# Edge sums of a graph network: even and odd edge tiles in the two column halves of the array

### What is the reference?

```python
idx_dst = edge_index[1]
sums = segment_sum(edge_feats, idx_dst, num_segments=n_nodes)      # 206250 x 128 -> nodes x 128
counts = segment_sum(ones(edges), idx_dst, num_segments=n_nodes)
mean_edge = sums / maximum(counts, 1.0)[:, None]
out = concatenate([node_feats, mean_edge, global_feats[batch]], axis=1)
h = einsum('ni,oi->no', out, W)
x = x + softplus(h) - log(2)
# layer 2: attention over the same edges; h rows gathered by src, softmax over each dst,
# aggregate, project, relu, add to x
```

### What was edited?

The 0/1 matrices are stored 64 columns wide, of which the last 8 stay zero. The products of even tiles go to partitions 0 to 63 of PSUM, those of odd tiles to 64 to 127, each half an accumulation of its own (7 and 6 tiles). ScalarE copies all 128 partitions. In place of the transpose, one product with a constant 128x56 matrix of two stacked identities adds the two halves and turns the sum.

```diff
-        onehot32 = work[:, 0:RING * J * W].rearrange("p (s j n) -> p s j n", j=J, n=W)
+        onehot32 = work[:, 0:RING * J * WS].rearrange("p (s j n) -> p s j n", j=J, n=WS)
...
-        window_sums = sb("window_sums", [W, 2, P])
+        window_sums = sb("window_sums", [P, 2, P])
+        fold = sb("fold", [P, W])
...
+            pool.memset(work[:, 0:RING * J * WS].rearrange("p (t n) -> p t n", n=WS)[:, :, W:WS], 0.0) \
+                .then_inc(margin_cleared, 1)
...
                 for j in range(J):
-                    mm = pe.matmul(pB[0:W, slot, 0:P], onehot32[:, edge_slot, j, :], rows[:, edge_slot, j, :],
-                                   start=(j == 0), stop=(j == J - 1))
+                    half = j % 2 * WS
+                    mm = pe.matmul(pB[half:half + WS, slot, 0:P], onehot32[:, edge_slot, j, :],
+                                   rows[:, edge_slot, j, :], start=(j < 2), stop=(j >= J - 2))
                 mm.then_inc(sums_ready, 1)
...
-                pe.transpose(pA[:, slot, 0:W], window_sums[:, slot, :], ident[0:W, 0:W]).then_inc(sums_turned, 1)
+                pe.matmul(pA[:, slot, 0:W], window_sums[:, slot, :], fold[:, :], start=True, stop=True) \
+                    .then_inc(sums_turned, 1)
...
+            pe.wait_ge(margin_cleared, 1)
+            pe.wait_ge(fold_made, 1)
...
-                act.activation(window_sums[:, slot, :], pB[0:W, slot, 0:P], ACT.Copy).then_inc(sums_copied, 1)
+                act.activation(window_sums[:, slot, :], pB[:, slot, 0:P], ACT.Copy).then_inc(sums_copied, 1)
...
+            dve.tensor_tensor(fold[:, :], ident[:, 0:W], ident[:, WS:WS + W], ALU.add).then_inc(fold_made, 1)
...
-                dve.tensor_tensor(onehot32[:, slot], window_iota[:, :].unsqueeze(1).to_broadcast(shape),
+                dve.tensor_tensor(onehot32[:, slot, :, 0:W], window_iota[:, :].unsqueeze(1).to_broadcast(shape),
...
-                    dve.tensor_reduce(hot_sum[:, slot, :], onehot32[:, slot].rearrange("p j n -> p n j"), AX.X,
+                    dve.tensor_reduce(hot_sum[:, slot, :], onehot32[:, slot, :, 0:W].rearrange("p j n -> p n j"), AX.X,
```

More of the change, by code:

```diff
@@ L226, in build @@
         zeroed = sem("zeroed")
+        fold_made = sem("fold_made")
+        margin_cleared = sem("margin_cleared")
         weight_turned = sem("weight_turned")
```

### What does the profiler show before the change?

How to read it: one execution, slowest core, us unless ns; L and a number is a source line. 1 busy time by engine, 2 the same in 40 slices (tenths; PEclk the granted TensorE clock), 3 DMA queues, 4 the chain that set the end, 5 groups by cost and what they waited for, 6 DMA issues and landing times.

```text
span 2775.3 us, 40106 instructions
## 1 busy us (share of the span) xinstructions
PE 2336.7 (84%) x12275; PEld 2205.1 (79%) x12276; DVE 1434.3 (52%) x2294; ACT 631.6 (23%) x1445; POOL 1612.0 (58%) x1675
## 2 busy tenths in 40 slices
PE   2899999754888888888888888888888888888885
PEld 2788888632888888888888888888888888888885
DVE  3666666583444445444544444454445444444443
ACT  1511111262222222222222222222222222222221
POOL 1000000264777777777777777777777777777732
PEclk7999999875555555555555555555555555555555
DMA  7566666311222222222222222222222222222213
GB/s 151 199 232 224 221 227 222 112 32 45 53 53 53 53 53 53 53 52 53 52 53 53 53 53 53 53 52 53 52 53 53 53 52 53 52 53 52 53 34 83
DMA packets 129309, 226.65 MB, mean 82 GB/s; under 512 B 61856, under 2 KB 87621, under 8 KB 129285
## 3 DMA queue, kind: packets, MB, share of 16 engines
q0 software_dynamic: 51584, 105.75, 14.5%
q1 hardware_dynamic: 77701, 120.60, 14.1%
HBM read 219.83 MB, written 6.40 MB: 82 GB/s over the span
## 4 chain that ended last, share of the span: by engine, by line
POOL 49%; issue 22%; PE 17%; DMA 6%; ACT 3%; DVE 2%; SPq 1%; ACTq 0%; POOLq 0%; DVEq 0%
POOL rows L489 48%; PE pB L555 12%; DMA rows<-h_table,srcs 3%; DMA X<-in_x_dram 2%; DMA rows<-h_table 2%; PE pA L671 1%; PE pD L704 1%; PE pA L565 1%; PE pD L578 1%; ACT onehot L810 1%; ACT onehot L839 1%; ACT onehot L799 0%; ACT rows L925 0%; PE pA L564 0%; PE pC L572 0%
## 5 line engine op out<-in xcount | busy, mean ns | idle before, releaser
L489 POOL DMA_INDIRECT rows<-h_table,srcs x1612 | 1523.0, 945 | 516.0 <-issue 516.0
L704 PEld LDWEIGHTS pD<-work,rows 128*128 128x128 f32 x3224 | 748.3, 334 | 6.7 <-DVE work L1300 1.3
L704 PE MATMUL pD<-work,rows 128*128 128x56 f32 x3224 | 731.3, 402 | 1.1 <-DVE work L1300 1.1
L671 PE MATMUL pA<-ident,rows 128*128 128x128 f32 x1612 | 462.9, 431 | 258.3 <-DMA rows<-h_table,srcs 255.2
L970 ACT ACTIVATE work<-pA 128x512 f32<-128x512 f32 x496 | 256.3, 517 | 1583.5 <-PE pA L671 1583.5
L671 PEld LDWEIGHTS pA<-ident,rows 128*128 128x128 f32 x1612 | 316.0, 239 | 294.2 <-issue 257.8
L555 PE MATMUL pB<-rows,work 128*56 128x128 f32 x3224 | 382.8, 277 | 6.1 <-DVE work L1074 5.8
L555 PEld LDWEIGHTS pB<-rows,work 128*56 128x56 f32 x3224 | 352.3, 131 | 22.6 <-issue 11.0
L679 PE MATMUL pB<-QK,work 128*128 x1612 | 356.7, 420 | 0.7 <-ACT work L970 0.7
L679 PE MATMUL pC<-QK,work 128*128 x1612 | 356.8, 420 | 0.7 <-ACT work L970 0.7
L679 PEld LDWEIGHTS pC<-QK,work 128*128 128x128 f32 x1612 | 351.3, 333 | 1.1 <-issue 1.1
(11 more groups left out here) (149 smaller groups left out, 1684.3 us busy)
## 6 DMA issues: line engine op xcount, KB each, us to landing
rows<-in_edge_attr_dram SPq DMA_DIRECT2D x124, 832.0 KB, 4.4
rows<-h_table,srcs POOLq DMA_INDIRECT x1612
X<-in_x_dram SPq DMA_DIRECT2D x1, 3125.0 KB
h_table<-rows SPq DMA_DIRECT2D x10, 312.5 KB
rows<-h_table SPq DMA_DIRECT2D x10, 312.5 KB
out_dram<-rows SPq DMA_DIRECT2D x10, 312.5 KB
srcs<-in_src_dram SPq DMA_DIRECT2D x124, 6.5 KB, 1.6
QK<-in_dst_dram SPq DMA_DIRECT2D x1, 799.5 KB, 12.7
```

What stands on the lines that cost most here:

```text
L489: pool.indirect_dma_start(out=rows[:, slot, j, :], out_offset=None, in_=h_table, in_offset=bass.IndirectOffsetOnAxis(ap=srcs[:, slot, j:j ...
L671: mm = pe.transpose(pA[:, 0, a * P:(a + 1) * P], rows[:, rows_slot, j, :], ident[:, :])
L704: mm = pe.matmul(agg_ps, rows[:, rows_slot, j, :], probs[:, j, :], start=(j == 0), stop=(j == J - 1))
```

### How fast was the old version?

| | |
|---|---|
| profiled execution | 2777.18 us, span 2775.3 us, mean granted clock 0.596 |
| TensorE busy, whole span | 2336.7 us (84%) |
| VectorE, ScalarE, GpSimd busy | 1434.3, 631.6, 1612.0 us |
| first product of the edge sums | at 26.30 us |
| last addition of the edge sums | at 532.58 us |
| copies of the sums in the statistics stretch | at 79.58, 84.02, 88.45 us: 4.43 us a group |
| projections of node pairs, three rounds apart | at 256.62 and 302.44 us: 15.27 us a round |

### Did it help?

The kernel now needs 5.1% less time.

The kernel takes 2636.02 us (median of 4 runs, 2635.95 to 2636.07) where the kernel before takes 2777.21 us: 141 us less, a ratio of 0.9491 with a 95% interval of 0.9475 to 0.9508.

A forecast was written before the change was run, and what follows sets the result against it. VectorE was to bound the edge sums, cutting node rounds from 15.27 to about 10.9 us. 25 rounds save 109 us and plain groups 7, together 116, less 8: 2669 us, 8 in 10 between 2646 and 2725.

The forecast's parts named there:

- The two halves stream at the same time: TensorE's edge sums: 13 products take the time of 7, about 1.65 us per group in place of 3.05.
- The fold costs about 0.1 us per group: TensorE's full-precision product in place of a transpose: about 0.4 us per round, or 0.1 us on each of 124 groups.
- halves that do not overlap: Strongest slower case: weight loads or streams go one after the other, fold dearer, 2789 us; chance of slower overall 0.11.
- VectorE takes over at about 10.9 us a round: Node rounds: VectorE's operations every 2.34 us plus up to 0.27 for the addition give 10.4 to 11 us.
- VectorE sets the new pace: Edge sums: with TensorE's round down to 10.3 us, VectorE limits at 10.4 to 11 us a round.
- TensorE's own round of 10.3 us: Node round on TensorE: 4 x 1.65 us of sums, 3.3 for turns, node work and h1 wait, about 0.4 fold.
- The plain groups save 7 us: The dozen plain groups before the node rounds save about 0.6 us each, 7 us.
- The first groups: The first ten groups, held by ScalarE's statistics at 4.43 us each, give nothing.
- The 8 us taken off for imperfect overlap, transfers and stalls: Deducted from the 116 us gain for imperfect overlap of weight loads, jostling transfers and stalls around h1.
- The estimate of 340 GB/s as their ceiling: Transfers in the edge sums: could do 340 GB/s, 2.5 us per group of 0.85 MB, just below VectorE's pace.
- a clock that falls as the array idles: Slower case: the granted clock falls as the array idles, working like halves that do not overlap; chance of slower overall 0.11.

### Why the prediction had the direction but too small a gain

The main cause of the gain of 141 us is that consecutive products of a group now run side by side in the two column halves of the array: the 13 products of a group take TensorE 1.74 us in place of 3.05, and a node round of four groups takes 10.08 us in place of 15.27. The main cause of the miss is the loop of VectorE, the next engine, which was put too long.

**The two halves stream at the same time: right.** The prediction expected 13 products in the time of 7, 1.65 us per group in place of 3.05. Measured were 1.74. With all tiles back in one half and the rest of the change kept, the group took 3.05 us again and the kernel 2791.7 us, against 2636.0 with both halves and 2778.1 for the kernel before, measured beside it. With two separate accumulations in the same columns it took 2812.4 us: a second accumulation without a second column half buys nothing. The Trainium skill's page "TensorE: Matmul & The Clock Gate", section "Part 3: Packing small matmuls — row/col tiling", reports a speedup of 2.38 times for three column tiles of 32 columns each that work together; here two of 64 give 3.05 / 1.74 = 1.75 times, where 13 slots against 7 would be 1.86.

**The fold costs about 0.1 us per group: near.** The fold is the product that adds the two halves and turns the sum in place of the transpose. With one half and the fold, a group with nothing but its turns took 3.47 us against 3.31 before, 0.16 us more, and the kernel 2791.7 us, where the prediction had 2789 for halves that do not overlap. In the changed kernel the turns take 0.38 us, from the first of them to the next sums, against 0.33 before, so there the fold costs only 0.05. Either is small beside the 1.3 us saved.

**VectorE takes over at about 10.9 us a round: this step failed, by its size, and it carries most of the miss.** The range given was 10.4 to 11 us, from a comparison and a reduction every 2.34 us and an addition of up to 0.27 more. These terms make 4 x 2.61 = 10.44 us at most, and nothing in the rows stands behind the further 0.46 us up to the 10.9 that entered the sum. The loop measured is shorter still, 2.46 us per group or 9.86 a round (10.08 less VectorE's wait of 0.22), for two reasons. From the start of the addition to the start of the next comparison pass 0.18 us, not 0.27, since their records overlap; a sum of durations overstates a loop of short operations. And the reduction fell from 1.49 to 1.41 us, because the matrices' rows now lie 64 values apart: stored 56 apart again, with both halves kept, it took 1.51 us and the kernel 2640.2 us, at 10.20 us a round. The round of the changed kernel measured 10.08 us.

**VectorE sets the new pace: right for the plain groups, wrong for the node rounds.** In the plain groups, those before the node rounds, TensorE waits for VectorE's matrices, and a group takes 2.47 us. In the node rounds between 210 and 280 us TensorE never waits for VectorE. In each it waits 0.96 us for the node tiles that ScalarE normalises, and VectorE waits 0.22 us for TensorE, so TensorE's own round of 10.08 us sets the pace. With that wait removed, by turning the node pair one group later, the round fell only to 9.91 us and the kernel to 2631.5: VectorE's loop lies right behind.

**TensorE's own round of 10.3 us: near, and partly by luck.** It was added up from 4 x 1.65 us of sums, 3.3 us for the rest of the round and 0.4 for the fold. But 15.27 less 4 x 3.05 leaves 3.07 us, not 3.3, and with it the sum is 10.07 us, beside 10.08 measured. The terms in it were each a little off: the sums were put 0.09 us per group too short, the fold too dear.

**The plain groups save 7 us: too little.** The prediction took a dozen at 0.6 us each. There are fourteen between ScalarE's statistics and the first node round. Each went from 3.31 to 2.47 us, 0.84 less, and the addition of the last of them came 11.5 us earlier. A saving of 0.6 fits the same loop of VectorE that was put too long (3.31 less a quarter of 10.9). The first groups, which the statistics hold at 4.43 us each, gave almost nothing, as forecast: the tenth group's addition came 0.6 us earlier.

**The 8 us taken off for imperfect overlap, transfers and stalls: not needed.** The transfers carried 337 GB/s with the engines busy for 0.93 of the time, and TensorE showed no wait for them between 210 and 280 us. The estimate of 340 GB/s as their ceiling was a little too low, since with the wait for ScalarE removed they reached 345, and 354 in the plain groups of the changed kernel (115 to 145 us).

Added up, the predicted time of 2669 us was 33 us too high. In the 25 node rounds 130 us were saved in place of 109, which is 21; in the groups before them 11.5 in place of 7, which is 4.5; and the deduction was 8. Some 11 of the 21 us are the 0.46 us per round that no row supports, and the rest is that VectorE's loop, and with it the round, proved shorter than even 10.44.

### What carries over to other kernels?

A product whose weights fill at most half the columns can, as here, run beside another one in the other half, if both halves accumulate for themselves and something cheap folds them afterwards; with a fold that also does a transpose that was needed anyway, 1.3 us of TensorE's 3.3 us per group went away. The kernel's time per plain group fell by 0.84 us only. What such a change is worth is then set by the next engine, so measure that engine's loop from start to start where it runs without waits, with all its operations in it, rather than add up their durations. And a change of layout made for one engine is also a change of step for the others that read it.

### What did the runs show that was not expected?

VectorE's reduction over the 13 tiles (each output sums values one matrix row apart) takes 1.41 us with rows 64 values of f32 apart and 1.49 to 1.51 with 56, for the same 728 values. It isn't quite constant: it averaged 1.44 us in the run whose node pair is turned one group later, whose DMA engines were busy for 0.98 of the time; that the two belong together is not shown. Why the step matters was not tried.

The prediction named a clock that falls as the array idles as a way to a slower kernel. The clock did fall: the faster sums left TensorE idle more often while ScalarE's statistics held the pace. The same window of the kernel before and of the kernel after (TensorE's busy time first, the granted clock third from the end):

```profile
70.00:100.00 30.00, 24.71 (x203) 22.38 (x202) 17.58 (x22) 26.65 (x149) 0.00 (x0) 0.98 0.58 193
```

```profile
70.00:100.00 30.00, 21.06 (x203) 18.43 (x203) 17.46 (x21) 26.65 (x149) 0.00 (x0) 0.73 0.59 196
```

With the same 203 records in both, the clock went from nearly always 2.4 GHz to 1.2 GHz for about half of the time. At the lower level the 26 records of a group span 3.25 us, still below the 4.43 us of ScalarE, so it cost almost nothing there: only the first groups after the statistics ran slow (the timeline below), and from 115 us on the clock was 1.00 again, through the node rounds.

```profile
108.80 3.25 PE L561 MATMUL pB<-rows,work 128*64 128x128 f32 x26 [2.19 <-DVE work L1084]
...
112.61 2.02 PE L561 MATMUL pB<-rows,work 128*64 128x128 f32 x26
...
114.94 1.74 PE L561 MATMUL pB<-rows,work 128*64 128x128 f32 x26
```
